# The chunk state as three fp32r matmul passes, with weighted values made one step ahead

### What does this kernel compute?

```python
qc, kc = (chunked(q), chunked(k))
xc = chunked(v * dt[..., None])
G = jnp.cumsum(gc, axis=-1)
scores = jnp.einsum('bhnid,bhnjd->bhnij', qc, kc)
decay = jnp.where(causal, jnp.exp(G[..., :, None] - G[..., None, :]), 0.0)
y_intra = jnp.einsum('bhnij,bhnjd->bhnid', scores * decay, xc)
k_dec = kc * jnp.exp(Glast - G)[..., None]
cstates = jnp.einsum('bhnjd,bhnje->bhnde', k_dec, xc)      # the chunk state
chunk_decay = jnp.exp(G[..., -1])
# scan: state = state * chunk_decay + cstates; prev is the state before each chunk
y_inter = jnp.einsum('bhnid,bhnde->bhnie', qc * jnp.exp(G)[..., None], prev)
y = (y_intra + y_inter)        # then rms norm, gate, and the output projection Wo
...
x = x + s * g
```

### What was edited?

The chunk state becomes three fp32r passes in place of one fp32 matmul. Its stationary side, the keys, is kept as a high half (ScalarE, as the copy before) and a low half (a new VectorE subtraction, `keys_lo`, in steps with h = 2, ahead of that step's decayed scores). Its moving side, the weighted values, gets a high half (a new ScalarE copy after `exp_cum`) and a low half (a new GpSimd subtraction after `y_lo`, ahead of `q_sum`). The weighted values themselves are made by VectorE at the end of the step before, after its last low halves, and no longer after rope in their own step.

```diff
@@ -133,7 +133,10 @@
         tq = sb("tq", 512)
         tr = sb("tr", 512)
         kT = [sb(f"kT{i}", UNIT) for i in range(2)]
-        kn = [sb(f"kn{i}", UNIT) for i in range(2)]
+        knh = [sb(f"knh{i}", UNIT, F32R) for i in range(2)]
+        knl = [sb(f"knl{i}", UNIT, F32R) for i in range(2)]
+        vsh = sb("vsh", 512, F32R)
+        vsl = sb("vsl", 512, F32R)
         v32 = [sb(f"v32{i}", UNIT) for i in range(2)]
         kr = sb("kr", UNIT)
         vT = sb("vT", UNIT)
...
-        act_names = ("w_hi", "expg", "decay", "ysq", "ysq_hi", "vT", "v32", "kn", "ln_ss", "rms", "y_hi",
+        act_names = ("w_hi", "expg", "decay", "ysq", "ysq_hi", "vT", "v32", "kn_hi", "vs_hi", "ln_ss", "rms", "y_hi",
-        (a_wh, a_eg, a_dec, a_y2, a_y2h, a_vT, a_v, a_kn, a_ln, a_r, a_yh, a_e, a_u, a_sg) = act_sems = [
+        (a_wh, a_eg, a_dec, a_y2, a_y2h, a_vT, a_v, a_knh, a_vsh, a_ln, a_r, a_yh, a_e, a_u, a_sg) = act_sems = [
-                     "ysq_lo", "ygated", "gclamp")
-        (v_scal, v_neg, v_sf, v_vs, v_rope, v_wl, v_acc, v_kr, v_st, v_y2l, v_yg, v_gc) = dve_sems = [
+                     "ysq_lo", "ygated", "gclamp", "kn_lo")
+        (v_scal, v_neg, v_sf, v_vs, v_rope, v_wl, v_acc, v_kr, v_st, v_y2l, v_yg, v_gc, v_knl) = dve_sems = [
-        pool_names = ("mask", "qsum", "ksum", "q_decayed", "gated_rms", "y_lo", "silu")
-        (g_mask, g_q, g_k, g_qe, g_t, g_yl, g_silu) = pool_sems = [sem("pool_" + n) for n in pool_names]
+        pool_names = ("mask", "qsum", "ksum", "q_decayed", "gated_rms", "y_lo", "silu", "vs_lo")
+        (g_mask, g_q, g_k, g_qe, g_t, g_yl, g_silu, g_vsl) = pool_sems = [sem("pool_" + n) for n in pool_names]
...
@@ -492,7 +495,7 @@
             def values(u, usb, n):
                 if n is not None:
                     pe.wait_ge(v_wl, after(n))
-                pe.wait_ge(a_kn, after(u))
+                pe.wait_ge(a_knh, after(u)); pe.wait_ge(v_knl, after(u))
                 project(pK, VALUES, usb, pe_vp)
 
             def values_transpose(u):
@@ -519,9 +522,9 @@
 
             def chunk_state(k, s, u):
                 if s % CU == 0:
-                    pe.wait_ge(a_kn, after(u))
-                pe.wait_ge(v_vs, after(k)); pe.wait_ge(v_st, after(k - 1))
-                mm(pC[:, :], chunk(kn, s), vs[:, :], True, True).then_inc(pe_cs, 1)
+                    pe.wait_ge(a_knh, after(u)); pe.wait_ge(v_knl, after(u))
+                pe.wait_ge(a_vsh, after(k)); pe.wait_ge(g_vsl, after(k)); pe.wait_ge(v_st, after(k - 1))
+                mm3(pC[:, :], chunk(knh, s), chunk(knl, s), vsh[:, :], vsl[:, :], True, True).then_inc(pe_cs, 1)
 
             def sum_squares(t):
                 pe.wait_ge(a_y2h, after(t)); pe.wait_ge(v_y2l, after(t))
@@ -784,7 +787,11 @@
             def keys(u, usb, k):
                 act.wait_ge(pe_kt, after(u))
                 act.wait_ge(pe_cs, after(k))
-                f(kn[usb][:, :], pK[:, :], ACT.Copy).then_inc(a_kn, 1)
+                f(knh[usb][:, :], pK[:, :], ACT.Copy).then_inc(a_knh, 1)
+
+            def weighted_hi(k):
+                act.wait_ge(v_vs, after(k)); act.wait_ge(pe_cs, after(k - 1))
+                f(vsh[:, :], vs[:, :], ACT.Copy).then_inc(a_vsh, 1)
 
             def rms(t):
@@ -833,6 +840,8 @@
                     h = s % CU
                     if nxt:
                         exp_cum(t + 1, s + 1, T)
+                    if s < KEPT:
+                        weighted_hi(K + s)
                     if ahead and h == 2:
                         keys(un, usb, K - 1 if s < CU else K + CU - 1)
                     if ahead and h == 3:
@@ -1010,7 +1019,7 @@
                 last.then_inc(v_sf, 1)
 
             def weighted_values(k, s, u):
-                dve.wait_ge(pe_cs, after(k - 1))
+                dve.wait_ge(g_vsl, after(k - 1))
                 if s % CU == 0:
                     dve.wait_ge(a_v, after(u))
                 tt(heads(vs[:, :]), chunk(v32, s).unsqueeze(1).to_broadcast([P, R, D]),
@@ -1040,6 +1049,10 @@
                 tt(kr[:, :], pK[:, :], cosT[:, tok], ALU.mult)
                 tt(vT[0:64, :], pK[64:128, :], sinT[64:128, tok], ALU.mult)
                 tt(vT[64:128, :], pK[0:64, :], sinT[0:64, tok], ALU.mult).then_inc(v_kr, 1)
+
+            def keys_lo(u, usb, k):
+                dve.wait_ge(a_knh, after(u)); dve.wait_ge(pe_cs, after(k))
+                minus(knl[usb][:, :], pK[:, :], knh[usb][:, :]).then_inc(v_knl, 1)
 
             def state(k, s):
                 dve.wait_ge(pe_cs, after(k)); dve.wait_ge(v_st, after(k - 1))
@@ -1092,6 +1105,8 @@
                     look = not (last and s >= CU)
                     usb = 1 if s < CU else 0
                     h = s % CU
+                    if look and h == 2:
+                        keys_lo(U + s // CU + 1, usb, K - 1 if s < CU else K + CU - 1)
                     if s == CH - 1 and not last:
                         dve.wait_ge(a_dec, after(t)); dve.wait_ge(v_vs, after(K + KEPT - 1))
                         scalars(ahead, 0, b, g + 1, v_neg)
@@ -1109,8 +1124,6 @@
                     if s == 1:
                         for k, m in o_late:
                             w_lo(N + m, SLOT[m], k, gnc[:, 0:1])
-                    if s < KEPT:
-                        weighted_values(K + s, s, U + s // CU)
                     if look and h == 1:
                         key_rope(U + s // CU + 1, usb)
                     dve.wait_ge(a_y2, after(t)); dve.wait_ge(a_y2h, after(t))
@@ -1121,6 +1134,10 @@
                         accumulate(t - 1, (s - 1) % CH, first)
                     for k, m in new:
                         w_lo(N + m, SLOT[m], k, gnc[:, 0:1] if m < WO else None)
+                    if s + 1 < KEPT:
+                        weighted_values(K + s + 1, s + 1, U + (s + 1) // CU)
+                    if s == CH - 1 and not last:
+                        weighted_values(K + KEPT, 0, U + 2)
                 if last:
                     gated(T + CH - 1)
@@ -1288,11 +1305,13 @@
                 rope(P0 + 1, 0)
                 for m_, k in order[8:10]:
                     w_lo(base + m_, m_ % RING, k)
+                keys_lo(b * UNITS, 0, b * STATES - 1)
                 gate_clamp(P0 + 1)
                 rope(P0 + 2, 0)
                 gate_clamp(P0 + 2)
                 rope(P0 + 3, 0)
                 gate_clamp(P0 + 3)
+                weighted_values(b * STATES, 0, b * UNITS)
                 steps(b, 0, True, False)
                 with dve.Fori(1, GROUPS - 1) as g:
                     steps(b, g, False, False)
@@ -1341,6 +1360,10 @@
                 pool.wait_ge(v_yg, after(t)); pool.wait_ge(pe_o, after(t - 1))
                 tt(yl[:, :], yw[:, :], yh[:, :].bitcast(F32), ALU.subtract).then_inc(g_yl, 1)
 
+            def weighted_lo(k):
+                pool.wait_ge(a_vsh, after(k)); pool.wait_ge(pe_cs, after(k - 1))
+                tt(vsl[:, :], vs[:, :], vsh[:, :].bitcast(F32), ALU.subtract).then_inc(g_vsl, 1)
+
             def silu(p, par, h):
                 pool.wait_ge(a_sg, after(p))
                 tt(s_v[:, par, h, :], gcb[:, :], sg[:, :], ALU.mult).then_inc(g_silu, 1)
@@ -1355,6 +1378,7 @@
 
             def steps(b, g, first, last):
                 T = b * STEPS + g * CH
+                K = b * STATES + g * KEPT
                 U = b * UNITS + g * 2
                 for s in range(CH):
                     t = T + s
@@ -1367,6 +1391,8 @@
                         silu(t + CU - 1, 1 if 0 < s <= CU else 0, (s - 1) % CU)
                     if not (first and s == 0):
                         y_lo(t - 1)
+                    if s < KEPT:
+                        weighted_lo(K + s)
                     if look:
                         pool.wait_ge(pe_s, after(t - 1))
                         q_sum(t + CU, usb, s % CU)
```

### Where does the old version spend its time?

One profiled execution on the slowest core, in us unless ns is written; L12 is line 12 of the kernel. 1 busy time (PEld: TensorE's weight loads), 2 busy tenths in 40 slices (PEclk: granted clock), 3 DMA queues, 4 the chain that ended last, 5 costly groups with the idle time before them and its releaser, 6 DMA issues. The chain is left out here.

```text
span 2058.1 us, 28538 instructions
## 1 busy us (share of the span) xinstructions
PE 1891.1 (92%) x8076; PEld 1413.2 (69%) x8076; DVE 1316.1 (64%) x2458; ACT 1082.7 (53%) x2134; POOL 1092.2 (53%) x850
## 2 busy tenths in 40 slices
PE   5899999999999999999668899999999999999995
PEld 4667777777777777776456677777777777777763
DVE  4557666666666666666655566666666666676665
ACT  4445655555555555545344555565555555555542
POOL 1246555555555555565512555556556555555554
PEclk9999999999999999999879999999999999999998
DMA  4211121201111111110342211112111211111103
GB/s 162 82 57 47 52 62 36 66 33 64 36 63 44 60 47 51 56 41 21 131 142 75 62 47 52 57 45 62 42 56 31 76 36 61 46 51 56 41 22 121
DMA packets 67786, 123.03 MB, mean 60 GB/s; under 512 B 8640, under 2 KB 9664, under 8 KB 67712
## 3 DMA queue, kind: packets, MB, share of 16 engines
q1 hardware_dynamic: 66144, 116.93, 17.9%
q0 software_dynamic: 1568, 5.24, 0.7%
HBM read 113.49 MB, written 8.65 MB: 59 GB/s over the span
## 5 line engine op out<-in xcount | busy, mean ns | idle before, releaser
L1337 POOL TENSOR_TENSOR yw<-yw,s 128x512 f32<-128x512 f32 x128 | 164.7, 1287 | 548.4 <-ACT yw L735 548.4
L735 ACT ACTIVATE dec<-dec,ahead 128x128 f32<-128x128 f32 x512 | 163.9, 391 | 230.2 <-POOL dec L1317 230.2
L1323 POOL TENSOR_TENSOR q<-tq,tr 128x512 f32<-128x512 f32 x128 | 220.6, 1724 | 85.3 <-DVE tr L1026 80.7
L436 PE MATMUL pQ<-xh,wh 128*128 128x512 f32 x512 | 250.4, 489 | 0.0
L735 ACT ACTIVATE yw<-pY 128x512 f32<-128x512 f32 x128 | 76.7, 600 | 307.7 <-PE pY L436 283.1
L992 DVE TENSOR_TENSOR wl<-raw,wh 128x512 fp32r<-128x512 f32 x168 | 118.4, 739 | 180.8 <-ACT wh L735 180.5
L436 PE MATMUL pO<-wh,yh 128*128 128x512 f32 x512 | 205.6, 401 | 11.9 <-POOL yl L1342 11.1
L1342 POOL TENSOR_TENSOR yl<-yw,yh 128x512 fp32r<-128x512 f32 x128 | 165.8, 1295 | 93.9 <-ACT yh L735 93.9
L436 PE MATMUL pG<-xh,wh 128*128 128x512 f32 x512 | 215.3, 420 | 0.0
L436 PE MATMUL pO<-wl,yh 128*128 128x512 f32 x512 | 204.2, 399 | 0.0
L436 PE MATMUL pO<-wh,yl 128*128 128x512 f32 x512 | 204.1, 399 | 0.0
(11 more groups left out here) (192 smaller groups left out, 4304.7 us busy)
## 6 DMA issues: line engine op xcount, KB each, us to landing
raw<-wstream SPq DMA_DIRECT2D x224, 256.0 KB, 2.8
gb<-decay_rows SPq DMA_DIRECT2D x128, 256.0 KB, 3.3
acc<-x SPq DMA_DIRECT2D x16, 256.0 KB, 7.4
q<-gate_layer SPq DMA_DIRECT2D x16, 256.0 KB, 4.2
s<-x SPq DMA_DIRECT2D x16, 256.0 KB, 4.4
out<-q POOLq DMA_DIRECT2D x16, 256.0 KB, 2.7
s<-lora_a SPq DMA_DIRECT2D x2, 1024.0 KB, 10.6
q<-lora_b SPq DMA_DIRECT2D x2, 1024.0 KB, 13.2
```

Source lines behind the costliest of these rows:

```text
L436: return nc.tensor.matmul(o, l, r, start=start, stop=stop)
L735: return nc.scalar.activation(o, i, func, **kw)
L1323: tt(q_v[:, par, h, :], tq[:, :], tr[:, :], ALU.add).then_inc(g_q, 1)
L1337: tt(heads(yw[:, :]), heads(yw[:, :]), chunk_of(s_v, s), ALU.mult).then_inc(g_t, 1)
```

### How fast was the old version?

| | before |
|---|---|
| median of 3 runs | 2058.08 us (2056.81 to 2060.86) |
| profiled execution | 2059.93 us, span 2058.1 us |
| granted TensorE clock, mean | 0.982 of full speed |
| PE busy | 1891.1 us, 92% |
| DVE busy | 1316.1 us, 64% |
| ACT busy | 1082.7 us, 53% |
| POOL busy | 1092.2 us, 53% |
| PE attention (pY) waiting for DVE's gated output (yw, L1057) | 60.1 us in all, 40 times, longest 2.1 us |
| PE sum of squares (pZ) waiting for DVE's low half (sl, L992) | 22.5 us in all, 22 times |
| POOL subtraction of a low half, 128x512 (yl, L1342) | 1295 ns each |
| POOL sum for the queries, 128x512 (q, L1323) | 1724 ns each |
| POOL sum for the keys, 128x512 (kT, L1327) | 1.78 us in step 1 of a group |

### What did the forecast say?

TensorE was taken to bound most steps, except those with h = 2, where it waits for VectorE's gated output. The sum was 2058 + 56 - 13 = 2101 us, given as 2095 since some may be absorbed, range 2070 to 2112.

### Did it help?

Slower: a run takes 4.6% more time than it did.

| | before | after |
|---|---|---|
| median | 2059.34 us (4 runs, 2056.81 to 2060.86) | 2154.07 us (4 runs, 2152.62 to 2154.39) |
| ratio | 1 | 1.046, 95% interval 1.0442 to 1.0478 |
| span of the profiled execution | 2058.1 us | 2152.7 us |
| granted TensorE clock, mean | 0.982 | 0.957 |
| PE attention (pY) waiting for the gated output | 60.1 us, 40 times | 95.7 us, 54 times |

The kernel is 95 us slower; the forecast was 2095 us, between 2070 and 2112. The sign was right; the loss that was forecast, 37 us, is less than half of the one measured.

What follows compares the result with a forecast made beforehand.

Steps and rivals of the forecast that it cites:

- The three passes gain 17 us, of which 13 count: Chunk state on TensorE: 0.15 us saved for each of 112 states, 17 us; about 30 states wait anyway, so 13 count.
- The key halves delay the decayed scores by 2.0 us in steps 2 and 6 of a group: Steps with h = 2: VectorE waits for ScalarE's halves and subtracts first, so decayed scores and attention come 2.0 us later.
- The key rope of step 1 starts 0.69 us earlier, so the stretch from step 1's attention to step 2's loses only 1.4 us: Ahead of step 2: the moved weighted values let the key rope start 0.69 us earlier, leaving a 1.4 us loss, 16 times.
- The stretch from step 5 to step 6 loses 2.4 us: Ahead of step 6: GpSimd's 1.3 us subtraction delays the key sum by about 0.4 us; loss about 2.4 us, 14 times.
- Other steps have slack for the moved work: Steps other than 2 and 6: the moved work was claimed to fit in slack, with no term in the sum.
- A longer wait costs its own length: TensorE's waits in steps 2 and 6: delays counted at their own length, 56 us in all, with no clock term.
- The forecast's way to the other side: VectorE's and GpSimd's delays find slack, TensorE's 17 us count in full: 2040 us; chance of faster 0.07.

### Why the prediction had the sign and missed the size

The main cause of the 95 us is a chain across VectorE, ScalarE and GpSimd that TensorE waits for in two steps of each group, made longer at two places and then charged again by TensorE's clock. The forecast had the first place nearly right, the second wrong, and the clock not at all. Two edits that take away the two places, the low half of the keys moved behind the gated output and GpSimd's new subtraction left out, bring the kernel from 2154 to 2066 us.

The kernel walks 16 groups of eight steps; in the 12 that are neither first nor last of a batch the loss is 6.07 us a group, 73 us of the 95, and it divides as follows. A step's length is the distance from its attention to the next one. Each part is from a kernel that changes that part alone, and counts only the steps that are named, so the parts need not add exactly. The other 22 us lie in the first and last groups and ahead of the first attention of each batch. There TensorE waits 2.5 us for the new low half of the keys, a wait that the forecast did not have.

| part | us a group | x 12 |
|---|---|---|
| key halves ahead of the decayed scores (steps 1 and 5 shorter by 1.11 and 1.03 with them behind) | 2.14 | 26 |
| GpSimd's subtraction (steps 1 and 5 shorter by 1.94 and 0.14 without it) | 2.08 | 25 |
| granted clock at half under the attention (steps 2 and 6 shorter by 1.71 and 0.53 with the waits filled) | 2.24 | 27 |
| rest, with the three passes and the moved multiply | -0.39 | -5 |

- **The three passes gain 17 us, of which 13 count.** The size per state was right: three passes held TensorE 0.69 us, the fp32 matmul 0.85. Alone in the kernel before they gave 8 us, not 13, since the steps around the exposed chain waited longer by what TensorE saved. The Trainium skill (FP8 and Floating Point Precision, "TensorE Precision Notes") counts four passes for true FP32; the 0.85 us here are 3.7 times the 0.23 us of an fp32r pass, near to it.
- **The key halves delay the decayed scores by 2.0 us in steps 2 and 6 of a group.** Right in kind, and nearly in size: from the start of the exponential to the decayed scores it was 0.53 us and became 2.26, 1.7 us more. 1.1 of that is the wait for the keys' halves, 0.6 the weighted values that now stand ahead of the state update (with the keys' low half moved behind the gated output it was 1.13 us). That multiply was not moved back alone, so its 0.6 us is read from the timeline.
- **The key rope of step 1 starts 0.69 us earlier, so the stretch from step 1's attention to step 2's loses only 1.4 us.** This step failed. The stretch lost 2.93 us. The key rope started 5.28 us behind the attention, not 4.08 (1573.79 to 1579.07; 1504.50 to 1508.58), so it came 1.20 us later and not 0.69 earlier. The place freed in VectorE's order did give 0.6 us, but VectorE's two low halves of Wo grew from 2.45 to 3.48 us because both now began under a GpSimd operation, and the gated output ahead of them, which had been ready 0.93 us before TensorE needed it, now had 0.15 us to spare. Both came from GpSimd's new subtraction: with it left out, the key rope started 3.34 us behind the attention, 0.74 earlier than before the change, as the forecast had it. That GpSimd and VectorE slow each other stood in the profile before: its mean for GpSimd's query sum, 1724 ns, is well above the 1295 ns of its subtraction of the same size, and I took GpSimd's 1.3 us only as a delay in GpSimd's own queue. The Trainium skill (SBUF — State Buffer, "Who interferes with whom") says that a VectorE instruction with two SBUF inputs contends with a GpSimd instruction that reads SBUF; the traces agree: VectorE's pair grew to 3.48 us, while in step 5 the key rope, which reads one input from PSUM, kept its 0.69 us beside the same GpSimd subtraction.
- **The stretch from step 5 to step 6 loses 2.4 us.** This step failed too: it lost 1.13. The key rope did start 0.61 us earlier here, which the forecast had counted for step 2 alone, and it reads PSUM, so GpSimd did not slow it. GpSimd's query sum took 1.28 us, not 1.80, since the weighted values no longer ran beside it. The mask started 4.94 us behind the attention where it had been 5.48, so the 0.4 us forecast for a late key sum did not come. The two stretches together lost 4.06 us a group where the forecast had 3.8; that their sum came out near is luck, as one was priced too low and the other too high.
- **Other steps have slack for the moved work.** Nearly so: step 3 grew by 0.38 us, with 0.42 us of new waiting ahead of step 4's attention; the other steps did not. With TensorE's waits filled by useless matmuls, it started step 2's attention 0.52 us later behind the gated output, that new waiting was gone, and step 3 was 12.50 us, not 13.07.
- **A longer wait costs its own length.** This was not said but assumed: the sum has no term for TensorE's clock. It is the costliest step that failed, 2.24 us a group, 27 us in the 12 inner groups. TensorE waited 1.81 us ahead of step 2's attention before, with the clock at full. After the change it waited 1.85 us for the sum of squares and then 2.1 us for the attention (3.7 us in the 3 of 12 groups where no dip came between), and the attention ran at a granted clock of 0.55, 1.58 us for what took 0.93. That is step 2's loss of 1.47 us, for which the forecast had nothing. With the waits filled by useless matmuls the clock stayed at 1.00 and the kernel took 2124 us, not 2154. Even that is above the forecast range, which ended at 2112. The Trainium skill (TensorE: Matmul & The Clock Gate, "The HAM clock gate") says that the clock is at half by default and that activity releases it; the filled kernel agrees.

The forecast's way to the other side, that all delays find slack and the kernel takes 2040 us, did not happen: steps 1 and 5 lost 2.93 and 1.13 us.

The parts do not add when taken away one at a time. Without GpSimd's subtraction alone the kernel took 2157 us: step 1 got 1.94 us shorter, but TensorE's two waits became one of 3.7 us, the dip fell wholly on the attention, and steps 2 and 6 grew by 1.07 us each. With the low half of the keys behind the gated output alone it took 2107 us, and with both 2066. In that last kernel the wait ahead of step 2's attention was still 2.6 us, and the clock dipped behind it in 2 of the 12 groups; after the change it had dipped in all 12. So the length of a wait did not settle by itself whether the clock fell, and what does is not shown here.

### What carries over to other kernels?

Before an operation goes to an engine that looks idle, look at what the neighbours run at that moment: VectorE instructions with two SBUF inputs beside a GpSimd tensor operation are the ones to mind, and an operation that nothing waits for cost 48 us here. Where a change lengthens a chain that TensorE already waits for, price the wait as its length, and keep a second price in the range, for matmuls at half clock right behind it, which may or may not come; the row to look at is the granted clock of that stretch. And put new low halves behind what the longest chain needs next: that one move, with no work saved, was worth 47 us here.

### What did the runs show of the hardware?

- When VectorE's low half of Wo, with its tensors in SBUF, and a GpSimd operation overlapped, the one that started second took longer. A low half that began 0.05 us ahead of GpSimd's query sum took 0.75 us, and the sum 1.85, where it took 1.28 us with nothing of the kind beside it; the next low half began under that sum and took 1.78. Two in a row that each began under a GpSimd operation took 3.48 us. An operation that reads PSUM was not touched: beside GpSimd's subtraction, the key rope took its 0.69 us, and GpSimd its 1.26. The timeline after, step 5:

```profile
1637.83 1.26 POOL L1365 TENSOR_TENSOR vsl<-vs,vsh 128x512 fp32r<-128x512 f32 x1
1638.02 0.69 DVE L1049 TENSOR_TENSOR kr<-pK,cosT 128x512 f32<-128x512 f32 x1
```

- TensorE's granted clock fell to half around waits of about 2 us in this kernel, which before the change had passed waits of 1.8 us inside its inner groups at full clock. But one length of wait went both ways: in the kernel with both edits, a wait of 2.61 us was followed by a granted clock of 1.00 over 4 us in one group, and one of 2.58 us by 0.66 in the next. One wait of 3.7 us (2157 us, GpSimd's subtraction left out) cost the attention and the gates behind it 2.70 us, 17.58 in place of the 14.88 us that step 2 takes at full clock.
- Up to 29 useless matmuls a group, in TensorE's waits, made the changed kernel 30 us faster (2124 in place of 2154 us).
